# A graph attention layer on one core: residual rows issued by GpSimd, and a reordered first stage with rows of x in natural order

**Profiler page.** How to read it: one execution, slowest core, us unless ns; L and a number is a source line. 1 busy time by engine, 2 the same in 40 slices (tenths; PEclk the granted TensorE clock), 3 DMA queues, 4 the chain that set the end, 5 groups by cost and what they waited for, 6 DMA issues and landing times. The chain is left out here.

```text
span 699.9 us, 12242 instructions
## 1 busy us (share of the span) xinstructions
PE 691.4 (99%) x3985; PEld 390.3 (56%) x3985; DVE 498.1 (71%) x1029; ACT 428.0 (61%) x663; POOL 151.2 (22%) x158
## 2 busy tenths in 40 slices
PE   8999999999999999999999999999999999999997
PEld 6775545555555555555555555555555555555556
DVE  7978556676776777677777767777676777777791
ACT  6866514766574667666565675567557665657680
POOL 2999860302002020301102030200303020020000
PEclk9999999999999999999999999999999999999999
DMA  8927966999999999999999999999999999999597
GB/s 329 360 94 146 204 139 136 215 211 222 221 216 237 211 216 227 224 225 212 230 216 223 223 231 214 230 212 226 230 214 230 204 224 227 232 223 168 111 191 150
DMA packets 295640, 147.92 MB, mean 211 GB/s; under 512 B 269504, under 2 KB 277696, under 8 KB 295616
## 3 DMA queue, kind: packets, MB, share of 16 engines
q1 hardware_dynamic: 295616, 147.62, 98.4%
HBM read 76.28 MB, written 4.19 MB: 115 GB/s over the span
## 5 line engine op out<-in xcount | busy, mean ns | idle before, releaser
L638 PE MATMUL ps_o<-v_hl,parts_t 128*128 128x512 f16 x960 | 324.7, 379 | 0.0
L640 PE MATMUL ps_o<-v_hl,parts_t 128*128 128x256 f16 x960 | 261.7, 273 | 0.0
L1283 DVE TENSOR_TENSOR parts<-prob,parts 128x1024 f16<-128x1024 f32 x119 | 152.6, 1282 | 107.0 <-ACT parts L978 106.9
L968 ACT ACTIVATE prob<-prob,exp_bias,exp_scale 128x1024 f32<-128x1024 f32 x128 | 158.7, 1240 | 1.1
L638 PEld LDWEIGHTS ps_o<-v_hl,parts_t 128*128 128x128 f16 x960 | 93.9, 98 | 111.8 <-DMA parts_t<-parts 0.3
L978 ACT CAST parts<-prob 128x1024 f16<-128x1024 f32 x120 | 125.6, 1046 | 30.6 <-DMA parts_t<-parts 28.8
L1234 DVE CUSTOM_DVE_ANT_0 prob<-ps_s,prob,p_max 128x512 f32<-128x512 f32 x154 | 115.1, 747 | 27.2 <-issue 20.2
L1012 ACT COPY ps_s<-ps_s 128x512 f32<-128x512 f32 x56 | 31.9, 570 | 155.5 <-DVE p_max L1234 150.7
L640 PEld LDWEIGHTS ps_o<-v_hl,parts_t 128*128 128x128 f16 x960 | 93.9, 98 | 34.3
L401 POOL TENSOR_TENSOR gf<-gf 128x128 f32<-128x128 f32 x14 | 12.8, 914 | 449.4 <-ACT gf L986 449.4
L579 PE MATMUL ps_s<-ht_hi,ga 128*128 128x512 f16 x168 | 63.7, 379 | 0.6 <-DVE p_max L1221 0.3
(11 more groups left out here) (161 smaller groups left out, 893.4 us busy)
## 6 DMA issues: line engine op xcount, KB each, us to landing
prob<-in_adj_dram SPq DMA_DIRECT2D x128, 512.0 KB, 4.6
x_out<-in_x_dram SPq DMA_DIRECT2D x32, 128.0 KB, 4.2
out_dram<-x_out SPq DMA_DIRECT2D x32, 128.0 KB, 4.4
prob<-in_x_dram SPq DMA_DIRECT2D x7, 512.0 KB, 8.5
parts_t<-parts SPq DMA_TRANSPOSE x120, 5.5
prob<-in_x_dram SPq DMA_DIRECT2D x2, 256.0 KB, 2.8
w_in<-in_L_gnn_W_V_dram SPq DMA_DIRECT2D x1, 256.0 KB, 5.5
w_in<-in_L_gnn_W_Q_dram SPq DMA_DIRECT2D x1, 256.0 KB, 6.5
```

The lines of the kernel that those rows point to most:

```text
L638: nc.tensor.matmul(ps_o[:, j % 2, :], parts_t[:, q, 0, col, :], v_hl[:, m, :], start=(m == 0), stop=False)
L640: last = nc.tensor.matmul(ps_o[:, j % 2, 0:D], parts_t[:, q, 1, col, :], v_hl[:, m, 0:D], start=False, stop=(m == TILES - 1))
L968: nc.scalar.activation(v, v, ACT.Exp, bias=exp_bias[:, j % 2:j % 2 + 1], scale=exp_scale[:, 0:1], accum_out=p_sum[:, j % UNROLL, q:q + 1]) ...
L1283: nc.vector.tensor_tensor(parts[:, q % 2, 1, :], prob[:, j % ABUFS, q * PAIR:(q + 1) * PAIR], parts[:, q % 2, 0, :], ALU.subtract).then_in ...
```

**Timings so far.**

- median of 3 runs: 700.71 us
- the profiled execution: its time / its span: 701.85 us / 699.9 us
- TensorE busy (matmul): 691.4 us, 99%
- VectorE busy: 498.1 us, 71%
- ScalarE busy: 428.0 us, 61%
- GpSimd busy: 151.2 us, 22%
- granted TensorE clock, mean: 0.999
- transpose of x (L509) / of a weight (L473), mean of one: 288 ns / 272 ns
- TensorE's longest waits: 1.5 us for `w_max` at L489, 1.3 us for the filler's operand at L466
- DMA turned part, issue to landing: 5.5 us

**Computes.**

```python
# x (4096, 256), adj (4096, 4096), W_Q, W_K, W_V (256, 256), all f32
h = jnp.maximum(_layernorm(x, axis=-1), 0.0)
scores = jnp.einsum('nd,md->nm', h @ W_Q, h @ W_K) * adj * (1 / sqrt(256))
out = x + softmax(scores, axis=1) @ (h @ W_V)
```

**Change tried.** Rows of x are loaded so that a partition holds rows 128 apart (packets of one row), not neighbouring ones; the weights likewise; the transposes then read and write contiguous columns. W_V is loaded behind group 1 of x. ScalarE's and VectorE's orders in the first stage change; TensorE's does not. GpSimd issues the residual loads, and all stores but the last, between its `combine` calls.

```diff
@@ -54,8 +54,7 @@
 
     x_tiles = x.rearrange("(t p) d -> t p d", p=P)
     adj_tiles = adj.rearrange("(t p) m -> t p m", p=P)
-    x_groups = x.rearrange("(g p b) d -> g p b d", p=P, b=BPC)
-    x_halves = x.rearrange("(h p b) d -> h p b d", p=P, b=BPC // 2)
+    x_groups = x.rearrange("(g b p) d -> g p b d", p=P, b=BPC)
 
     ctx = ExitStack()
     with ctx:
...
@@ -228,12 +228,6 @@
             return ps_s[:, 1, :].rearrange("p (d n) -> p d n", d=DC) if g == 1 else ps_g[:, :, :]
 
         w_max_rows = (ps_s[:, 0, BANK:BANK + P], ps_s[:, 0, BANK + P:BANK + 2 * P])
-        x_columns = x_rows.rearrange("p g b (n d) -> p g b n d", d=DC)
-
-        def h_keys(g):
-
-            return h_bank(g).rearrange("p d (n b) -> p d n b", b=BPC)
-
         def h_half(k):
 
             return ps_g[:, k, :].rearrange("p (d n) -> p d n", d=DC)
...
@@ -266,14 +260,14 @@
                              adj[bass.ds(row, P), q * PAIR:(q + 1) * PAIR]).then_inc(adj_loaded[j % ABUFS][q], 16)
 
             def load_weight(n, w):
-                sp.dma_start(w_in[:, n, :, :], w.rearrange("(p c) n -> p c n", p=P)).then_inc(w_loaded[n], 16)
-
-            sp.dma_start(x_rows[:, 0, 0:HALF], x_halves[0]).then_inc(x_first_loaded, 16)
-            sp.dma_start(x_rows[:, 0, HALF:BPC], x_halves[1]).then_inc(x_loaded[0], 16)
-            load_weight(0, w_v)
+                sp.dma_start(w_in[:, n, :, :], w.rearrange("(c p) n -> p c n", p=P)).then_inc(w_loaded[n], 16)
+
+            sp.dma_start(x_rows[:, 0, 0:HALF], x_groups[0][:, 0:HALF]).then_inc(x_first_loaded, 16)
+            sp.dma_start(x_rows[:, 0, HALF:BPC], x_groups[0][:, HALF:BPC]).then_inc(x_loaded[0], 16)
             for g in range(1, GROUPS):
                 sp.dma_start(x_rows[:, g], x_groups[g]).then_inc(x_loaded[g], 16)
                 if g == 1:
+                    load_weight(0, w_v)
                     load_weight(1, w_q)
                     load_weight(2, w_k)
                 if g == 5:
...
@@ -281,8 +275,6 @@
                         load_adj(0, 0, q)
             for q in range(PAIRS):
                 load_adj(0, 1, q)
-            for t in range(2):
-                sp.dma_start(x_out[:, t, :], x_tiles[t]).then_inc(res_loaded[t], 16)
             for g in range(GROUPS):
 
                 sp.wait_ge(ht_full, g + 1)
...
@@ -303,33 +295,16 @@
                     await_count(weighed, lin(i, UNROLL * PAIRS, PAIRS * (j - 1) + q + 1))
                 sp.dma_start_transpose(parts_t[:, q].rearrange("p h b n -> p (h b) n"),
                                        parts[:, q % 2].rearrange("p h m -> p (h m)")).then_inc(turned[q], 16)
-
-            def store_tile(i, j):
-
-                await_count(out_ready, lin(i, UNROLL, j + 1))
-                row = (UNROLL * i + j) * P
-                sp.dma_start(out[bass.ds(row, P), :], x_out[:, j % 2, :]).then_inc(stored, 16)
-
-            def load_residual(i, j):
-
-                await_count(stored, lin(i, 16 * UNROLL, 16 * (j - 1)))
-                row = (UNROLL * i + j) * P
-                sp.dma_start(x_out[:, j % 2, :], x[bass.ds(row, P), :]).then_inc(res_loaded[j % 2], 16)
 
             for t in range(2):
                 for q in range(PAIRS):
                     transpose_pair(0, t, q)
                     load_adj(0, t + ABUFS, q)
-            store_tile(0, 0)
-
             def tile(i, j, ahead):
                 for q in range(PAIRS):
                     transpose_pair(i, j, q)
                     if ahead:
                         load_adj(i, j + ABUFS, q)
-                    if q == 1:
-                        load_residual(i, j)
-                store_tile(i, j - 1)
 
             def turn(i, v, more):
                 tile(i, 2 + 2 * v, more)
...
@@ -345,8 +320,6 @@
             tile(LOOPS, 4, False)
             for q in range(PAIRS - 1):
                 transpose_pair(LOOPS, 5, q)
-                if q == 1:
-                    load_residual(LOOPS, 5)
             q = PAIRS - 1
             sp.wait_ge(low_pool, 1)
             sp.wait_ge(weighed, PAIRS * (TILES - 4) + q + 1)
...
@@ -354,24 +327,21 @@
                                    parts[:, q % 2].rearrange("p h m -> p (h m)")).then_inc(turned[q], 16)
             transpose_own(0, 0)
             transpose_own(0, 1)
-            store_tile(LOOPS, 4)
             transpose_own(0, 2)
             transpose_own(0, 3)
-            load_residual(LOOPS, 6)
-            transpose_own(1, 0)
-            store_tile(LOOPS, 5)
-            transpose_own(1, 1)
-            transpose_own(1, 2)
-            load_residual(LOOPS, 7)
-            transpose_own(1, 3)
-            store_tile(LOOPS, 6)
-            store_tile(LOOPS, 7)
-            sp.wait_ge(stored, 16 * TILES)
+            for q in range(PAIRS):
+                transpose_own(1, q)
+            sp.wait_ge(out_ready, TILES)
+            sp.dma_start(out[(TILES - 1) * P:TILES * P, :], x_out[:, 1, :]).then_inc(stored_last, 16)
+            sp.wait_ge(stored, 16 * (TILES - 1))
+            sp.wait_ge(stored_last, 16)
 
         @block.gpsimd
         def _(pool):
             nc.gpsimd.memset(ln_eps[:], LN_EPS / H_UP ** 2).then_inc(eps_ready, 1)
             nc.gpsimd.memset(spare, 1.0).then_inc(spare_ready, 1)
+            for t in range(2):
+                nc.gpsimd.dma_start(x_out[:, t, :], x_tiles[t]).then_inc(res_loaded[t], 16)
             pool.wait_ge(w_up_ready, 1)
             nc.gpsimd.tensor_scalar(w_in[:, 0], w_in[:, 0], w_up[:, 0:1], None, ALU.mult).then_inc(wv_scaled, 1)
             pool.wait_ge(wv_scaled, 1)
...
@@ -450,13 +420,37 @@
                 pool.wait_ge(t_step, step + 15)
                 low(c, 1, 0, r2).then_inc(t_built, 1)
 
-            for n in range(1, (TILES - FIRST) // 2):
-                combine(n)
+            def store_tile(t):
+
+                pool.wait_ge(out_ready, t + 1)
+                nc.gpsimd.dma_start(out[t * P:(t + 1) * P, :], x_out[:, t % 2, :]).then_inc(stored, 16)
+
+            def load_residual(t):
+
+                pool.wait_ge(stored, 16 * (t - 1))
+                nc.gpsimd.dma_start(x_out[:, t % 2, :], x_tiles[t]).then_inc(res_loaded[t % 2], 16)
+
+            store_tile(0)
+            load_residual(2)
+            for n in range((TILES - FIRST) // 2 - 1):
+                store_tile(2 * n + 1)
+                load_residual(2 * n + 3)
+                combine(n + 1)
+                store_tile(2 * n + 2)
+                load_residual(2 * n + 4)
+            store_tile(TILES - 5)
+            load_residual(TILES - 3)
 
             q = PAIRS - 1
             pool.wait_ge(high_done, PAIRS * (TILES - 2))
             nc.gpsimd.tensor_tensor(parts[:, q % 2, 1, :], prob[:, (TILES - 3) % ABUFS, q * PAIR:(q + 1) * PAIR],
                                     parts[:, q % 2, 0, :], ALU.subtract).then_inc(low_pool, 1)
+
+            store_tile(TILES - 4)
+            load_residual(TILES - 2)
+            store_tile(TILES - 3)
+            load_residual(TILES - 1)
+            store_tile(TILES - 2)
 
         @block.tensor
         def _(pe):
...
@@ -492,10 +486,10 @@
             def transpose_half(k):
 
                 pe.wait_ge((norm_first, norm_ready)[k], 1)
-                keys = h_half(k).rearrange("p d (n b) -> p d n b", b=HALF)
                 for d in range(DC):
                     for b in range(HALF):
-                        last = nc.tensor.transpose(keys[:, d, :, b], x_columns[:, 0, k * HALF + b, :, d], ident[:])
+                        last = nc.tensor.transpose(h_half(k)[:, d, b * P:(b + 1) * P],
+                                                   x_rows[:, 0, k * HALF + b, d * P:(d + 1) * P], ident[:])
                 last.then_inc((ht_first_full, ht_full)[k], 1)
 
             def transpose_h(g):
...
@@ -506,7 +500,8 @@
                     pe.wait_ge(ht_lo_done, g if g > 2 else 1)
                 for d in range(DC):
                     for b in range(BPC):
-                        last = nc.tensor.transpose(h_keys(g)[:, d, :, b], x_columns[:, g, b, :, d], ident[:])
+                        last = nc.tensor.transpose(h_bank(g)[:, d, b * P:(b + 1) * P],
+                                                   x_rows[:, g, b, d * P:(d + 1) * P], ident[:])
                 last.then_inc(ht_full, 1)
 
             def project_v(g, tiles=range(BPC)):
...
@@ -915,41 +910,41 @@
             normalise_half(1)
             h_high_half(0)
             std_of(1)
+            h_high_half(1)
+            normalise(1)
+            act.wait_ge(w_transposed, 1)
+            nc.scalar.copy(wq_t[:].rearrange("p a b -> p (a b)"), ps_o[:, 0, :]).then_inc(wq_t_ready, 1)
             act.wait_ge(w_transposed, 1)
             nc.scalar.copy(wk_t[:].rearrange("p a b -> p (a b)"), ps_o[:, 1, :]).then_inc(wk_t_ready, 1)
-            act.wait_ge(w_transposed, 1)
-            nc.scalar.copy(wq_t[:].rearrange("p a b -> p (a b)"), ps_o[:, 0, :]).then_inc(wq_t_ready, 1)
-            normalise(1)
-            h_high_half(1)
             std_of(2)
```

(73 more changed lines are left out.)

**After the run.** The kernel now needs 3.9% more time.

| | before | with the change |
|---|---|---|
| median, 5 runs each | 700.71 us (700.0 to 701.98) | 727.45 us (726.41 to 732.24) |
| ratio, 95% interval | | 1.0389 (1.0357 to 1.0421) |
| profiled execution: time / span | 701.85 / 699.9 us | 732.24 / 730.4 us |
| TensorE busy | 691.4 us | 697.9 us |
| granted clock, mean | 0.999 | 0.984 |

The kernel became 26.7 us slower; 710.0 us with a range to 716.0 was forecast. The profiled execution is the longest of the five, 4.8 us above the median, so differences between the two traces add up to more than the median shows.

What follows compares the result with a forecast made beforehand. The prediction took TensorE to bound the kernel, with only the first 40 us and last 20 mattering: 700.7 + 11 (first stage) - 0.7 (transposes) - 1.5 (end) + 0.5 (clock) = 710.0 us, range 704.5 to 716.0.

Steps and rivals of the forecast that it cites:

- TensorE bounds the kernel, so a delay before the first projection moves the end one for one: Whole kernel: TensorE busy 691.4 of 699.9 us, matmuls back to back from the first projection, so earlier delays reach the end.
- That is 11 us: First stage: reordered lists and later W_V move the first score matmul from 25.30 to about 36.5 us, never regained.
- A low granted clock could add some microseconds; I put 0.5: After the new gaps on TensorE: a low granted clock could add some microseconds, counted as 0.5 us.
- The contiguous transposes may save 0.7 us: Transposes of x: contiguous columns may save 16 ns each, 0.7 us in all behind the first score matmul.
- At the end SyncE's issue chain loses a store and a load: 1.5 us: Kernel's end: a store of 1.02 us and a load of 0.74 leave SyncE ahead of the last turned part, gaining 1.5.
- GpSimd stands ahead of each combine with slack; I count nothing: GpSimd's stores and loads precede each combine, which has several microseconds of slack before its products; counted as no cost.

**Why the prediction was wrong.**

The direction was right and the size was not: 710.0 us was forecast, 727.45 measured. **The main cause of the slowdown is the new order of ScalarE's and VectorE's lists in the first stage, with the later load of W_V: alone it made the kernel 3.23% slower (724.77 us beside 702.12), 22.6 of the 26.7 us. About half of that hangs on the late scale of the weight product and the clock lost with it: with the scale put back about where it stood, in the kernel that was otherwise changed, 11.8 us came back.** The rest of the slowdown, 4.3 us by the ratio measured, comes from the residual transfers on GpSimd. The forecast put 11.5 us on the first stage (11 and 0.5 for the clock) and a gain of 1.5 us on the transfers; these two misses, of 11 and 6 us, are nearly all of the 17.5 us by which it was off.

- **"TensorE bounds the kernel, so a delay before the first projection moves the end one for one": right.** With only the orders changed the first product with turned parts came 22.5 us later, and the kernel took 22.6 us longer. In the whole change it came 24.0 us later (91.4 us instead of 67.4), and nothing behind it caught up.
- **"That is 11 us": the step that failed, and its size, not its mechanism.** The time of the first score matmul was walked from meeting to meeting of the three engines, 25.3 us before and 36.5 forecast. All the places that this walk named are where TensorE waited: 5.4 and 3.5 us for a maximum (`spread_max`), 2.9 for the copy of W_K, 5.1 for `m_lo`, 3.0 for `g_lo`. But each came later than said: VectorE's maximum of W_V ended at 10.86 us (forecast 9.5), the weight product began at 19.57 (16.5), the second `spread_max` at 26.07 (22.5), `g_tile` at 37.65 (30.5), the first score matmul at 47.50 (36.5). At each meeting one engine waits for one that itself had just waited, and every under-estimate is handed on. It began with group 1's statistics, which stand ahead of W_V's maximum and started at 8.61 us only, when their rows had landed.
- **"A low granted clock could add some microseconds; I put 0.5": eleven times too small.** The clock fell to 0.67 on average between 30 and 40 us, and projection matmuls started 0.21 us apart at the 1.2 GHz level instead of 0.11 at 2.4. With filler matmuls in the five gaps the clock stayed at 1.00 and 0.8%, 5.6 us, came back; in the traces the first score matmul moved from 47.50 to 41.44 us. So of the 11 us by which it missed its forecast, 6 were the clock and 5 the chain itself. The Trainium skill, page "TensorE: Matmul & The Clock Gate", section "What's actually happening", says that "the default state is throttled, and activity releases the throttle"; this trace agrees, as the stretches at 1.2 GHz (0.53 of full clock from 26 to 32 us, 0.52 from 38 to 42) came behind waits of 3.5 and 5.1 us, and vanished with the filler.
- **"The contiguous transposes may save 0.7 us": true of TensorE's work, not to be seen in the time.** With the layout alone the seven groups of transposes between 13 and 45 us took 7.4 us instead of 8.2. The kernel took 701.86 us beside 702.12, ratio 1.0002 (0.9988 to 1.0017), which neither shows nor excludes a gain of 0.7 us. A cost of the smaller packets is not to be seen either.
- **"At the end SyncE's issue chain loses a store and a load: 1.5 us": wrong.** (The two issues named add up to 1.8 us.) With the residuals alone on GpSimd the four transfers among the last turned parts were gone from SyncE's list (3.9 us of issue), and the issue of the eight turned parts grew from 18.2 to 23.8 us. The forecast took SyncE's time at a turned part as fixed, and it was not. From the last product with turned parts of the steady turns to the end it took 27.2 us instead of 26.3, and 27.7 in the whole change. Why the issue grew is not shown.
- **"GpSimd stands ahead of each combine with slack; I count nothing": right about the combines, which TensorE never waited for, and wrong about the cost.** Residuals on GpSimd alone made the kernel 0.62% slower (707.03 us beside 702.12). The turned parts took 5.9 us to land instead of 5.5 at the median (longest 8.5 instead of 7.5), and TensorE with its weight loads sat idle 9.5 us before them instead of 0.3, though SyncE waited for parts more than before and so had time to spare. In the five traces with the residuals on GpSimd this idle time was 2.9 to 11.4 us, in the three with them on SyncE 0.3 to 1.0. The Trainium skill, page "DMA: Bandwidth & Descriptors", section "Queues, rings and completion order", says that each DMA engine goes round its queues packet by packet; that would let GpSimd's transfers step between the packets of a turned part. The longer landings fit this, but no run separates it from another cause, so the mechanism stays open, and so does which of the stores and loads it is. What is shown is the cost and where it arises.

The parts add up: order 1.0323, layout 1.0002 and residuals 1.0062 multiply to 1.0389, the measured ratio. With intervals of 0.2 to 0.4% on each, the agreement to the last digit is luck. Inside the first stage 10.8 of the 22.6 us were not taken apart: the later load of W_V, the later copies of W_Q and W_K, and the lists behind `g_tile`.

**What to carry to other kernels.**

When a change reorders the lists of two engines that feed a third in turn, walk the chain with the real durations and the landing times, and do not take the result for an upper bound: here each meeting point added its own lateness, and the walk came out 5 us short of 16 even without the clock. Then ask of every gap that it opens on TensorE whether the clock survives it. And a transfer moved to another engine's queue is not gone: where the DMA side is nearly full (share 0.9 and more in 33 of the 40 slices of the kernel before), taking transfers off the issuing engine bought nothing, and the transfers that matter landed later.

**What the runs showed of the hardware.**

- Gaps of 3 to 5 us on TensorE in the first 50 us were followed by stretches at 1.2 GHz in some cases and not in others. In the changed kernel TensorE waited 3.0 us before 47.50 us, its next matmuls still started at the full pace, and from 49 to 52 us the granted clock was 0.50 with TensorE busy throughout. With only the orders changed it waited 3.0 us before 47.27 us, and the clock from 49 to 52 us was 1.00; with the scale of the product put back it waited 3.0 us before 36.27 us, and the clock was 1.00 from 32 to 60 us. So the length of such a gap alone did not decide it.
- Issuing a turned part held SyncE for 3.4 to 3.5 us in the steady turns, at the median, whether or not the residuals were in its list (3.53 us before, 3.42 with the residuals on GpSimd).
- Loads of x with one row of 1 KB per packet instead of four rows landed about as fast: with the layout alone the loads of 512 KB took 8.6 us from issue to landing at the median, before 8.5, and W_V's load 4.7, before 5.5.
